# Expert outputs of a routed FFN: gathers of sorted rows replaced by per-tile scatters to token order

### What is the reference?

```python
# layer 0: feats are the 2048 normalised and modulated tokens
scores = feats @ centroids.T
expert = argmax(scores, axis=1)                       # one of 8
alpha = sigmoid(sum(feats * centroids[expert], -1))
# _sublayer: layernorm, * gamma + beta, relu MLP 128 -> 512 -> 128, residual
y = _sublayer of the token's own expert
out = alpha * y + (1.0 - alpha) * feats
...
# layer 1
logits = x @ Wr + br
idx, gate = argmax(logits), softmax(logits)[argmax]
for ei in range(8):
    h = gelu(xf @ W1[ei] + b1[ei]); y = h @ W2[ei] + b2[ei]
    out = out + y * (gate * (idx == ei))[:, None]
...
x = x + gb * ffn(layernorm(x) * (1 + cb) + sb)        # both layers
```

### Which lines change?

Rows in the sorted array get one more column: the token number as a float (129 columns, rows 144 floats apart). The blocks scattered to `xs` therefore come from a buffer `send` of 129 columns per token. The padding rows are preset with zeros and with row numbers from 2048 up, so they go to rows of their own behind the tokens. For each expert tile Pool copies the two columns of token numbers to int32 (`rowid`) and scatters the two halves of `ysb` to `yt` in DRAM, in token order. The stores on ScalarE's queue and the 16 gathers are gone; the sync queue waits for all scatters, then issues four plain loads of 512 tokens each, ahead of its 24 small loads in layer 0. The load of the next rows into a buffer waits for the copy of its token numbers. VectorE's loop over tiles is unrolled.

```diff
@@ -17,6 +17,7 @@
 MT = T // ET + E - 1
+ROW, PITCH = D + 1, 144
 NB = 5
@@ -131,7 +132,7 @@
         tmp = sb("tmp", [P, CH])
-        big = sb("big", [P, 8 * T])
+        big = sb("big", [P, 8 * T + NT])
         scr = sb("scr", [P, 19, CH])
@@ -156,6 +157,9 @@
         posi = sb("posi", [P, NT], i32)
+        toki = sb("toki", [P, 2 * MT], i32)
+        tokf = sb("tokf", [P, 2 * MT])
+        rowid = sb("rowid", [P, NB, 2], i32)
         wgt = sb("wgt", [P, NT])
@@ -167,8 +171,8 @@
-        xs_d = [dram(f"xs{k}", (MT * ET, D)) for k in (0, 1)]
-        ys_d = [dram(f"ys{k}", (MT * ET, D)) for k in (0, 1)]
+        xs_d = [dram(f"xs{k}", (MT * ET, PITCH)) for k in (0, 1)]
+        yt_d = [dram(f"yt{k}", (T + MT * ET, D)) for k in (0, 1)]
         mod_d = dram("mod_rows", (2, B * 4 * D))
@@ -200,9 +204,10 @@
         e0 = NB * BLOB
-        xt = [big[:, e0 + k * ET:e0 + (k + 1) * ET] for k in range(NB)]
-        ysb = [big[:, e0 + (NB + k) * ET:e0 + (NB + k + 1) * ET] for k in range(NB)]
-        assert e0 + 2 * NB * ET <= 5 * T
+        xt = [big[:, e0 + k * 2 * ROW:e0 + (k + 1) * 2 * ROW].rearrange("p (q d) -> p q d", d=ROW) for k in range(NB)]
+        e1 = e0 + 2 * NB * ROW
+        ysb = [big[:, e1 + k * ET:e1 + (k + 1) * ET] for k in range(NB)]
+        assert e1 + NB * ET <= 5 * T
         h1 = [scr[:, 2 * k:2 * k + 2, :].rearrange("p a (f t) -> p (a f) t", f=2) for k in range(NB)]
@@ -211,6 +216,9 @@
+
+        blank = big[:, 6 * T:6 * T + 2 * MT * ROW].rearrange("p (t d) -> p t d", d=ROW)
+        send = big[:, 7 * T:7 * T + NT * ROW].rearrange("p (t d) -> p t d", d=ROW)
@@ -243,7 +251,7 @@
         CREDITED = {
-            "Activation": "ys_out0 ys_out1 ys_out2 ys_out3 ys_out4 ln2_hT  ln0_hT f0_h2T f1_h2T t_h1",
+            "Activation": "ln2_hT  ln0_hT f0_h2T f1_h2T t_h1",
             "DVE": "scan hc yg x_a t_ys t_ytT",
@@ -282,12 +290,11 @@
-            sp.wait_ge(s("zeroed"), 1)
+            sp.wait_ge(s("zeroed"), 2)
             for k in range(2):
                 for m in range(2):
-                    sp.dma_start(xs_d[k][m * MT * P:(m + 1) * MT * P, :].rearrange("(t p) d -> p t d", p=P),
-                                 big[:, 6 * T:6 * T + MT * P].rearrange("p (t d) -> p t d", d=D)
-                                 ).then_inc(s("zeros_out"), 16)
+                    sp.dma_start(xs_d[k][m * MT * P:(m + 1) * MT * P, 0:ROW].rearrange("(t p) d -> p t d", p=P),
+                                 blank[:, m * MT:(m + 1) * MT, :]).then_inc(s("zeros_out"), 16)
@@ -327,8 +334,8 @@
                 def load_rows(t, m):
-                    sp.dma_start(xt[m].rearrange("p (q d) -> p q d", d=D),
-                                 xs_d[k][ds(t * ET, ET), :].rearrange("(q p) d -> p q d", p=P)).then_inc(s(f"tile_in{m}"), 16)
+                    sp.dma_start(xt[m], xs_d[k][ds(t * ET, ET), 0:ROW].rearrange("(q p) d -> p q d", p=P)
+                                 ).then_inc(s(f"tile_in{m}"), 16)
@@ -340,13 +347,18 @@
                         load_weights(t, m)
+                        sp.wait_ge(s("t_id"), t + (k * MT - NB + 1))
                         load_rows(t, m)
...
+                for m in range(NB):
+                    sp.wait_ge(s(f"ys_out{m}"), 32 * (k + 1) * (MT // NB))
+                for c in range(NC):
+                    sp.dma_start(yall[:, ts(c, CH)].rearrange("p (t d) -> p t d", d=D),
+                                 yt_d[k][ts(c, CH), :].rearrange("(t p) d -> p t d", p=P)).then_inc(s(f"y_in{c}"), 16)
+
...
-            for m in range(NB):
-                sp.wait_ge(s(f"ys_out{m}"), 16 * (MT // NB) + CREDIT)
             for m in range(RING):
@@ -437,7 +449,13 @@
                     nc.gpsimd.memset(xraw[k][h][:, :, 0:PAD], 0.0).then_inc(s("consts"), 1)
-            nc.gpsimd.memset(big[:, 6 * T:6 * T + MT * P], 0.0).then_inc(s("zeroed"), 1)
+            nc.gpsimd.memset(blank[:, :, 0:D], 0.0).then_inc(s("zeroed"), 1)
+            nc.gpsimd.iota(toki[:, :], pattern=[[P, 2 * MT]], base=0, channel_multiplier=1).then_inc(s("pool_step"), 1)
+            pool.wait_ge(s("pool_step"), own.next())
+            nc.gpsimd.tensor_copy(tokf[:, :], toki[:, :]).then_inc(s("pool_step"), 1)
+            pool.wait_ge(s("pool_step"), own.next())
+            nc.gpsimd.tensor_scalar(blank[:, :, D:ROW], tokf[:, :].unsqueeze(2), 1.0, float(T), ALU.mult, ALU.add
+                                    ).then_inc(s("zeroed"), 1)
             nc.gpsimd.memset(pick[:, :], 0.0).then_inc(s("pool_step"), 1)
@@ -516,7 +534,12 @@
                 key = ("ln1_xn", "ln3_xn")[k]
-                rows = [v[:, :].rearrange("p (b t d) -> p b t d", b=B, t=2) for v in (xn, h2)]
+                rows = [xn[:, :].rearrange("p (b t d) -> p b t d", b=B, t=2),
+                        (h2.rearrange("p (b t d) -> p b t d", b=B, t=2),
+                         send[:, :, 0:D].rearrange("p (b t) d -> p b t d", t=2))[k]]
+                if k:
+                    pool.wait_ge(s("x_f0"), NC)
+                nc.gpsimd.tensor_copy(send[:, :, D:ROW], tokf[:, 0:NT].unsqueeze(2)).then_inc(s("ids"), 1)
                 for b in range(B):
@@ -529,24 +552,34 @@
-            def experts(k, rows):
+            def experts(k):
                 pool.wait_ge(s("zeros_out"), 64)
                 pool.wait_ge(s("r_pos"), k + 1)
+                pool.wait_ge(s("ids"), k + 1)
                 for t in range(NT):
...
                         out=xs_d[k], out_offset=bass.IndirectOffsetOnAxis(ap=posi[:, t:t + 1], axis=0),
-                        in_=rows[:, t * P:(t + 1) * P], in_offset=None).then_inc(s("r_xs_out"), 16)
-                for m in range(NB):
-                    pool.wait_ge(s(f"ys_out{m}"), 16 * (k + 1) * (MT // NB) + CREDIT)
-                for t in range(NT):
-                    nc.gpsimd.indirect_dma_start(
-                        out=yall[:, t * P:(t + 1) * P], out_offset=None, in_=ys_d[k],
-                        in_offset=bass.IndirectOffsetOnAxis(ap=posi[:, t:t + 1], axis=0)
-                        ).then_inc(s(f"y_in{t // GT}"), 16)
-
-            experts(0, xn)
+                        in_=send[:, t, :], in_offset=None).then_inc(s("r_xs_out"), 16)
+
+                def rows_back(i, m):
+                    t = i * NB + m
+                    pool.wait_ge(s(f"tile_in{m}"), i * 32 + (32 + 32 * k * (MT // NB)))
+                    if i or k:
+                        pool.wait_ge(s(f"ys_out{m}"), 32 * (k * (MT // NB) + i))
+                    nc.gpsimd.tensor_copy(rowid[:, m, :].unsqueeze(2), xt[m][:, :, D:ROW]).then_inc(s("t_id"), 1)
+                    pool.wait_ge(s("t_id"), t + (k * MT + 1))
+                    pool.wait_ge(s("t_ys"), t + (k * MT + 1 + CREDIT))
+                    for q in range(2):
+                        nc.gpsimd.indirect_dma_start(
+                            out=yt_d[k], out_offset=bass.IndirectOffsetOnAxis(ap=rowid[:, m, q:q + 1], axis=0),
+                            in_=ysb[m][:, q * D:(q + 1) * D], in_offset=None).then_inc(s(f"ys_out{m}"), 16)
+
+                for t in range(MT):
+                    rows_back(t // NB, t % NB)
+
+            experts(0)
@@ -591,7 +624,7 @@
             pool.wait_ge(s("r_h2"), 2 * B)
-            experts(1, h2)
+            experts(1)
@@ -738,22 +771,11 @@
-                def store(t, m):
-                    act.wait_ge(s("t_ys"), t + (k * MT + 1 + CREDIT))
-                    act.dma_start(ys_d[k][ds(t * ET, ET), :].rearrange("(q p) d -> p q d", p=P),
-                                  ysb[m].rearrange("p (q d) -> p q d", d=D)).then_inc(s(f"ys_out{m}"), 16)
-
...
                     tile(0, m, True)
-                    if m >= 3:
-                        store(m - 3, m - 3)
                 with act.Fori(1, MT // NB) as i:
...
                         tile(i, m, False)
-                        store(i * NB + (m - 3), (m - 3) % NB)
-                store(MT - 3, NB - 3)
-                store(MT - 2, NB - 2)
-                store(MT - 1, NB - 1)
@@ -863,7 +885,7 @@
                 for t in range(NT):
-                    V.tensor_scalar(dst[:, t * P:(t + 1) * P], src[:, t * P:(t + 1) * P], meanvar[:, 2 * t:2 * t + 1],
+                    V.tensor_scalar(dst[:, t, :] if key == "lnf" else dst[:, t * P:(t + 1) * P], src[:, t * P:(t + 1) * P], meanvar[:, 2 * t:2 * t + 1],
                                     rstd[:, t:t + 1], ALU.subtract, ALU.mult).then_inc(s(f"{key}_xn"), 1)
@@ -1087,8 +1109,8 @@
                     dve.wait_ge(s("t_yb"), t + (k * MT + 1))
-                    if stored is not None:
-                        dve.wait_ge(s(f"ys_out{m}"), stored * 16 + 16 * k * (MT // NB) + CREDIT)
+                    if stored or k:
+                        dve.wait_ge(s(f"ys_out{m}"), 32 * (k * (MT // NB) + stored))
                     V.tensor_copy(ysb[m], pb[4][:, 0:ET]).then_inc(s("t_ys"), 1)
@@ -1097,8 +1119,8 @@
                     if m >= 3:
-                        rows_out(m - 3, m - 3, None)
-                with dve.Fori(1, MT // NB) as i:
```

(8 more changed lines are left out.)

### What does the profiler show before the change?

One profiled execution on the slowest core, in us unless ns is written; L12 is line 12 of the kernel. 1 busy time (PEld: TensorE's weight loads), 2 busy tenths in 40 slices (PEclk: granted clock), 3 DMA queues, 4 the chain that ended last, 5 costly groups with the idle time before them and its releaser, 6 DMA issues.

```text
span 765.8 us, 8799 instructions
## 1 busy us (share of the span) xinstructions
PE 498.4 (65%) x2384; PEld 284.2 (37%) x2392; DVE 493.3 (64%) x753; ACT 296.0 (39%) x538; POOL 345.7 (45%) x266
## 2 busy tenths in 40 slices
PE   4886486776876876520799545459889844089940
PEld 2422132332332422420588422124444323068830
DVE  3984898998998996784133268637878458013312
ACT  3775444343433442130244122126777732034410
POOL 4262799999999986337000177100000015700025
PEclk9985778888798979755699856558999965579985
DMA  8704035445445553032166128932350001327613
GB/s 234 244 15 82 28 99 125 101 111 113 96 108 123 100 104 127 1 100 90 49 198 198 51 60 167 208 120 43 56 74 2 4 0 48 146 72 207 170 48 96
DMA packets 71187, 76.94 MB, mean 100 GB/s; under 512 B 7584, under 2 KB 54112, under 8 KB 70896
## 3 DMA queue, kind: packets, MB, share of 16 engines
q1 hardware_dynamic: 60944, 68.39, 36.4%
q0 software_dynamic: 2048, 4.20, 1.9%
q10 hardware_dynamic: 8160, 3.93, 1.7%
HBM read 58.77 MB, written 17.60 MB: 100 GB/s over the span
## 4 chain that ended last, share of the span: by engine, by line
PE 36%; DVE 20%; POOL 14%; issue 10%; DMA 9%; ACT 4%; SPq 4%; POOLq 0%; DVEq 0%; another core or an unknown queue 0%; ACTq 0%
PE pb L1426 8%; PE pb L1434 7%; DMA scr<-bc_rows 4%; DVE xn L866 4%; PE pb L1358 4%; PE pb L1529 4%; POOL big L544 4%; POOL xs L538 4%; PE pb L1515 3%; DVE hT L930 3%; POOL modrow L507 3%; DVE big L889 3%; PE pb L1335 2%; POOL xn L498 2%; POOL scr L507 2%
## 5 line engine op out<-in xcount | busy, mean ns | idle before, releaser
L714 ACT ACTIVATE pb<-big,aneg 128x510 f32 x128 | 83.0, 680 | 124.8 <-DVE hT L930 67.5
L544 POOL DMA_INDIRECT big<-ys,posi x32 | 30.9, 966 | 153.7 <-DMA ys<-big 144.6
L738 ACT ACTIVATE scr<-pb,big 128x256 f32<-128x256 f32 x120 | 50.1, 471 | 124.7 <-PE pb L1426 124.2
L1189 DVE TENSOR_REDUCE mx<-pb 128x4 f32<-128x1024 f32 x64 | 77.2, 1217 | 26.2 <-PE pb L1498 25.3
L507 POOL TENSOR_TENSOR scr<-big,scr 128x1024 f32<-128x1024 f32 x32 | 75.4, 2368 | 27.6 <-DVE big L914 17.1
L817 ACT ACTIVATE scr<-pb 128x512 f32<-128x512 f32 x128 | 71.4, 592 | 38.6 <-PE pb L1515 37.0
L930 DVE TENSOR_TENSOR_SCAN hT<-pb,modrow 128x1024 f32<-128x1024 f32 x32 | 72.6, 2278 | 9.9 <-POOL modrow L507 9.9
L1358 PE MATMUL pb<-xn,ident 128*128 128x512 f32 x128 | 72.0, 704 | 7.8 <-POOL xn L498 7.8
L507 POOL TENSOR_TENSOR modrow<-big,scr 128x1024 f32<-128x1024 f32 x32 | 76.8, 2420 | 0.0
L930 DVE TENSOR_TENSOR_SCAN scr<-pb,scr 128x1024 f32<-128x1024 f32 x32 | 72.7, 2279 | 2.9 <-POOL scr L507 2.6
L1358 PE MATMUL pb<-scr,ident 128*128 128x512 f32 x128 | 66.0, 645 | 1.6 <-DVE xn L938 1.4
(11 more groups left out here) (196 smaller groups left out, 903.0 us busy)
## 6 DMA issues: line engine op xcount, KB each, us to landing
scr<-bc_rows SPq DMA_DIRECT2D x64, 256.0 KB, 4.9
big<-in_blob SPq DMA_DIRECT2D x30, 515.5 KB, 3.8
modrow<-bc_rows SPq DMA_DIRECT2D x24, 256.0 KB, 3.6
big<-qk_parts SPq DMA_DIRECT2D x32, 192.0 KB, 5.3
modrow<-mod_rows SPq DMA_DIRECT2D x2, 2048.0 KB, 7.2
xs<-big SPq DMA_DIRECT2D x4, 960.0 KB, 9.1
big<-xs SPq DMA_DIRECT2D x30, 128.0 KB, 3.6
ys<-big ACTq DMA_DIRECT2D x30, 128.0 KB, 3.6
```

The lines of the kernel that those rows point to most:

```text
L544: nc.gpsimd.indirect_dma_start(out=yall[:, t * P:(t + 1) * P], out_offset=None, in_=ys_d[k], in_offset=bass.IndirectOffsetOnAxis(ap=posi[: ...
L714: nc.scalar.activation(dA[n % 2][:, h, :, 1:L], dlt[:, h, ts(c, CH)].rearrange("p (b l) -> p b l", b=2)[:, :, 1:L], ACT.Exp, scale=aneg[:, ...
L738: nc.scalar.activation(h1[m][:, f, :], pb[1 + f // 2][:, (f % 2) * ET:(f % 2 + 1) * ET], func, bias=blob[m][:, O_B1 + f:O_B1 + f + 1]).the ...
L1189: V.tensor_reduce(mx[:, half, :, place, :], pairs[n % 2][:, :, :].rearrange("p k (q l) -> p k q l", q=2), AX.X, ALU.max, negate=True).then ...
```

### How fast was the old version?

| | before |
|---|---|
| time, median of 3 runs | 762.61 us (762.3 to 765.24) |
| the profiled execution: time, span | 767.58 us, 765.8 us |
| TensorE busy, share of the span | 498.4 us, 65% |
| VectorE busy | 493.3 us, 64% |
| Pool busy | 345.7 us, 45% |
| ScalarE busy | 296.0 us, 39% |
| chain that ended last, by engine | PE 36%, DVE 20%, POOL 14%, issue 10%, DMA 9% |
| L544 (gathers) in that chain | 4% of the span |
| L538 (scatters to `xs`) in that chain | 4% of the span |

### Faster or slower?

The kernel now needs 1.7% less time.

| | before | after |
|---|---|---|
| time, median | 762.61 us (762.3 to 765.24) | 750.38 us (748.48 to 752.67) |
| ratio, 95% interval | | 0.983 (0.981 to 0.985) |
| the profiled execution: time, span | 767.58 us, 765.8 us | 748.48 us, 746.7 us |
| Pool busy | 345.7 us | 379.9 us |
| TensorE busy | 498.4 us | 494.4 us |

The account below looks back on a forecast made before the run. Each expert layer was taken to end behind Pool's queue of 16 gathers. 762.6 - 7.8 (second layer) + 1.8 (first layer, bound by sync queue issue) = 756.6 us, range 751.5 to 763.5.

Parts of the forecast that it names:

- the gathers at the end go away: End of the kernel: the 16 gathers of 1.25 us each, from 739.96 to about 760, are replaced by per-tile scatters.
- Pool keeps up with the tiles: Expert tiles: Pool's scatters take about 3.1 us per tile against TensorE's 4.0 us, with little to spare.
- the sync queue's 24 small loads take the gathers' place: First layer: the queue's issue time, 17.9 us for 24 loads, replaces 20 us of gathers, so their removal wins nothing.
- The failed step: Second layer, end of the kernel: four combines end at 755.3 against 763.1 before, -7.8 us.
- the last scatter: Second layer: last copy to `ysb` ends at 737.3, Pool finishes its last scatter at 742.5.
- its landing: Second layer: the last scatter's data needs 2.5 us to land, at 745.
- the plain loads: Second layer: four loads of 256 KB, 4.9 us from issue to landing, first chunk in at 749.5.
- four combines: Second layer: four combines of 1.45 us, no longer spaced by gathers, end at 755.3.
- The second step that missed: First layer: sync queue waits for the last scatter (about 442), issues four loads (2.8 us), then 24 (17.9 us): 462.5, +1.8 us.
- The other side: Expert tiles: Pool needs 4.6 us per tile instead of 4.0, adding 18 us over 30 tiles: 775 us; slower given 0.14.

### Why was the prediction wrong?

Forecast were 756.6 us, with a range of 751.5 to 763.5; measured were 750.4 us, against 762.6 before.

**The main cause** of the 12.2 us is the end of the kernel: from the last copy to `ysb` to the end of the last combine it took 25.83 us with 16 gathers and 14.38 us with per-tile scatters and plain loads, 11.45 us less. In the kernel before (timeline, start us, us):

```profile
736.83 0.42 DVE L1092 COPY big<-pb 128x256 f32<-128x256 f32 x1 [0.59 <-PE pb L1442]
762.39 0.69 DVE L1136 TENSOR_TENSOR x<-x,big 128x512 f32<-128x512 f32 x1
```

In the kernel after:

```profile
729.17 0.43 DVE L1114 COPY big<-pb 128x256 f32<-128x256 f32 x1 [0.59 <-PE pb L1464]
733.38 0.96 POOL L575 DMA_INDIRECT yt<-big,rowid  x1 [0.30 <-issue]
738.58 0.69 DVE L1156 TENSOR_TENSOR big<-big,hT 128x512 f32<-128x512 f32 x1 [8.99 <-DMA big<-yt]
743.29 0.69 DVE L1158 TENSOR_TENSOR x<-x,big 128x512 f32<-128x512 f32 x1
```

It holds in every one of the eight kernels profiled: 25.8 to 26.0 us in the four kernels whose second layer gathers, 14.3 to 14.6 us in the four whose second layer scatters. With `bc_rows` at one and the same address, changing the second layer alone gave the ratio 0.975 (0.972 to 0.979) to the kernel before, changing both 0.976 (0.972 to 0.979), changing the first alone 0.992 (0.989 to 0.995), and changing neither 0.991 (0.988 to 0.995). The kernel with the first layer alone changed has the wider rows and VectorE's unrolled loop in both layers, and its end still took 25.95 us, so these two parts of the change don't shorten it.

**The direction and the main mechanism came as forecast.** The forecast was that the gathers at the end go away, that Pool keeps up with the tiles, and that in the first layer the sync queue's 24 small loads take the gathers' place. All three were seen.

**The failed step: the end was put at -7.8 us and was -11.4 us.** The forecast added up the last scatter, its landing, the plain loads and four combines to 18.0 us, against 25.8 us before; two of these terms above all were mis-sized. The terms, counted from the end of the last copy to `ysb`:

| term | forecast, us | measured, us |
|---|---|---|
| to the end of the last scatter instruction | 5.2 | 4.7 |
| from there to its landing | 2.5 | 1.3 |
| plain loads issued, first chunk in, combine begins | 4.5 | 3.0 |
| four combines | 5.8 | 5.4 |
| sum | 18.0 | 14.4 |

Two of them carry 2.7 us of the 3.6. The landing: the chain's piece "DMA big<-ys,posi", 2.52 us, starts at the start of the gather instruction (759.12) and contains its 0.95 us on Pool; the forecast added it behind the end of the scatter and so counted 0.95 us twice. In the kernel after, the piece of 2.23 us starts at 733.38, where the last scatter instruction starts, and the data is in at 735.61; the remaining 0.3 us is that this scatter's piece is shorter than the gather's 2.52 us. The Trainium skill, DMA: Bandwidth & Descriptors, section "Latency and other measured facts", puts the first byte of a DMA issued on the GpSimd at about 1 us and names the emission on that engine's processor as its overhead. The first byte can't be read from this trace; the 0.96 us of instruction inside the 2.23 us is of that size. The load: the forecast took 4.9 us from the median of the scan stage's broadcast loads (and added 4.5 of it: 745 + 4.9 would be 749.9, not 749.5). Here the first of four loads of the same 256 KB, with nothing else under way, was in after 2.9 us. Whether the lighter traffic or the different access pattern makes the difference was not separated.

**The second step that missed: the first layer was put at +1.8 us and was -0.6 us.** The same early landing counts here (6.1 us from the last copy to the first load's issue instead of 8), and the four loads took 2.1 us of issue instead of 2.8. The 24 small loads took 17.9 us, as forecast. With both steps as measured the same sum reads 762.6 - 11.45 - 0.6 = 750.6 us, against 750.4 measured. So close an agreement is in part chance: the stages outside the change vary by 2 to 3 us from kernel to kernel, as told below.

**That the queue takes the gathers' place in the first layer is shown by two runs.** With the 24 loads merged into 6, the changed kernel came from the last copy to `ysb` to the first store of `qk_parts` in 21.7 us instead of 26.1; in the kernel before the same merging took this stretch from 26.7 to 28.8 us, since there the store waits for Pool behind its gathers. So 4.3 us of this stretch lay behind the queue's issue time in the changed kernel. The whole time, 747.9 against 750.4 us, is not clear of the noise.

**The other side, a Pool too slow for the tiles, didn't come.** At full rate Pool needs 2.7 us per tile (the last two tiles' first scatters start at 429.40 and 432.10), not the 3.1 us estimated, against 3.9 us from tile to tile. The scatters of 516-byte rows to `xs` weren't dearer either: 0.96 us of Pool in the median, as with 512 bytes before.

**What is not the change.** The scan stage takes 198 us or 204 to 206.5 us according to where `bc_rows`, and with it `mod_rows` and `qk_parts`, lies in DRAM. The kernels before and after both lie on the slow side; moving the arrays gave 5.5 us in the one (against 764.2 us for the kernel before measured beside it) and 5.3 us in the other. The change is worth 1.7% at their own addresses and 1.6% at equal ones, so the address adds next to nothing to the difference between them. How the address brings about the late loads is open; only three addresses were seen.

**Partly open: the attention and the expert stages.** The attention took 107.2 to 108.6 us in the three kernels built from the code before and 105.1 to 105.4 us in the five built from the code after, with the same instructions. TensorE's granted clock differs there (start and end, its length, busy time of each engine, then the granted clock as a share of 2.4 GHz). Before, where the first exponential is at 506.5:

```profile
514.00:518.00 4.00, 3.75 (x31) 1.42 (x31) 2.04 (x3) 2.13 (x4) 0.00 (x0) 0.50 0.01 2
518.00:522.00 4.00, 3.97 (x34) 1.59 (x32) 2.44 (x3) 1.85 (x5) 0.00 (x0) 0.63 0.00 0
```

After, where it is at 501.3:

```profile
505.00:509.00 4.00, 3.69 (x37) 1.48 (x33) 2.22 (x4) 1.86 (x5) 0.00 (x0) 0.73 0.00 0
```

In the one the clock is still at 1.2 GHz (0.50) 11.5 us after the first exponential, in the other it rises to 2.4 GHz within 8 us. Over all eight kernels the stage is the longer the more of it ran at 1.2 GHz. In the five built from the code after it was 5.3 to 6.0 us, for 105.1 to 105.4 us of stage. In the three built from the code before it was 14.5, 15.2 and 10.4 us, for 108.3, 108.6 and 107.2 us.

The expert stages differ in the same way, in kernels of both kinds. Where the clock rose 5.4 to 6.2 us after the stage's first transpose, the stage took 64.7 to 65.0 us; where it rose 9.6 to 10.6 us after it, 66.5 to 67.1 us. In the profiled pair the first experts' 2.1 us go with this. Why the clock rises sooner or later was not isolated, so whether the attention's 2 to 3 us belong to the change stays open.

### What carries over to other kernels?

A serial tail of many small indirect DMAs is worth moving into the pipeline, as scatters from each tile as it is finished, where the engine that issues them has time (2.7 of 3.9 us here); where another queue already fills the same stretch, as 24 small loads did in the first layer, the same move gains next to nothing (0.6 us) until that queue is shortened too. When adding up a chain, look from which moment a DMA piece counts: here it contained the issuing instruction, and a load's time should be taken from a stretch with the same traffic and the same kind of load. Before a variant is compared, see whether it moved an array in DRAM: stages with unchanged instructions are the control, and here they showed 5 us that the edit had not earned.

### What did the runs show of the hardware?

An unused DRAM array that shifted `bc_rows` (and `mod_rows` and `qk_parts` with it) from byte 7,979,008 to 14,499,840 took 5.5 us (0.9%) off the kernel before, with no instruction changed, and cut Pool's waits for its loads in the scan stage from 10.5 to 1.0 us; the median load stayed at 4.9 us. Six merged loads instead of 24 saved issue time, but put their data in flight at once and the first combine, which needs four gathers beside them, began 3.8 us later. The attention stage took 105.1 to 105.4 us where 5.3 to 6.0 us of it ran at the granted clock of 1.2 GHz, and 107.2 to 108.6 us where 10.4 to 15.2 us did, with the same instructions.
